# Token embeddings in runs between front steps, slot map and tree operands on 128 rows, and a later issue of expert weights

## The chip, the cores and the metric

The kernel runs on one core of one Trainium2 chip. The metric is the device time in microseconds of one execution of the whole program. In the profile PE is TensorE (matmuls), DVE is VectorE, ACT is ScalarE, POOL is GpSimd, and SP is the engine that issues most of the DMAs.

## The reference

A small vision tower on 64 images of 96 x 96: patch embedding to 37 tokens of 192 features each (2368 tokens), then two layers. Each sub-layer takes a layer norm of h and adds its result to h.

```python
h = _L0_tok_ref(x, ...)                    # patches @ W + b, class token, positions
h = h + _L0_attn_ref(_layernorm(h), ...)   # mamba as a ratio of cumulative sums, 16 states
h = h + _L0_ffn_ref(_layernorm(h), ...)    # top-2 of 8 experts, silu(x Wg) * (x Wu) @ Wd
h = h + _L1_attn_ref(_layernorm(h), ...)   # mamba forward + backward, 16 states, + x
h = h + _L1_ffn_ref(_layernorm(h), ...)    # tree of 21 nodes: gelu of logits on a path @ W_out
```

In the first mamba, per state n (of 16) and channel (of 384): a suffix sum of delta * A, its exponential, a cumulative sum of delta * x * B times that exponential, divided by the exponential, times C. The routed experts work on slots: each token goes to two of eight experts.

## The kernel before

`build` runs, one after another: `preset` (a block of its own that loads the 128 x 128 identity `ident` and sets `eps_ln`, line 123), `ratio_phase` (names begin with `a_`), `expert_phase` (`s_` for the route stage, `e_` for the tile stage, `b_` for what both share), `mix_phase` (`c_`) and `tree_phase` (`d_`). A barrier of all engines stands between blocks. Each block writes one instruction stream per engine by hand; the order in the stream is the order of execution, and semaphores tie the streams together.

**Ratio phase.** The tokens are cut into 8 chunks of 8 images, 296 columns each; a chunk is a unit of the mamba. `front(0)` runs once ahead of the loop. It embeds all eight chunks (`f_tok(c)`: 12 matmuls of 128 x 96 by 288 columns, two halves of the features times six pieces of the patch; `tokens(c)` on DVE adds positions into `h_all`) and, between them, makes the layer norm and projections of unit 0: `f_mean`, `cent`, `norm_sq`, `f_var`, `keep_var` (copies the variance out of PSUM), `norm_z` on POOL, then `f_xi` (input projection), `f_xpad`, `f_conv` (four taps as diagonal matmuls), `f_silu`, `f_gate`, `f_dbl`, `f_xdbl`, `f_dt`, `f_abs`, `logs`, `f_dx`, and the first B products on POOL. `main(x)` runs the 16 states (steps) of unit x: per step `decay` and `ratios` on ACT, the B product (line 1144) on POOL, on DVE a scan (line 1614), a multiply by the ratio and, for some, a product with C; on PE `add_up` sums the results of a state into the PSUM tile `ps_y` (lines 1207 and 1214 with the skip product). The projections of the next unit are spread over the steps of `main(x)`: conv at step 1, silu and gate at 4, dbl and xdbl at 6, dt at 7, abs at 8, logs at 9, norm of a later chunk at 8 to 11. The input chunks come through two buffers `xin[0]`, `xin[1]`.

**Expert phase.** The route stage finds each token's two experts and shares, counts with two matmuls (`ps_rank`, `ps_tot`) and numbers the slots. Then eight times, for 8 of 64 columns, DVE makes one-hot tables, `is_tile` (is the tile of this slot n, in two halves, one times the token's code and one times its share) and `is_row` (is the row n), on 74 rows, and `place(i)` on PE multiplies them into `ps_map` (8 matmuls, 16 passes of fp32). The finished map gives the index lists. SP meanwhile issues the 24 loads of the experts' weights (`load_w`, line 1815, 576 KB each). The tile stage then works on 44 tiles of 128 slots: POOL fetches rows by an indirect DMA (`e_zx`, line 2053), PE turns them (line 2086) and multiplies by gate, up and down weights of the tile's expert; PE waits for `s_ready`, which SP raises once the weights of a group have landed.

**Tree phase.** DVE finds the path of every token and makes a coefficient per node (`coefficients`); per chunk PE turns them (line 2359, 74 x 21 to 21 x 74), DVE copies them to `coef_t`, PE multiplies by `w_node` (line 2368), and DVE adds into `outc`, which has two buffers.

The functions that the diff touches, with what calls them:

## Time and profile before

| | us |
|---|---|
| median of 3 runs (lowest, highest) | 2168.56 (2165.94, 2168.61) |
| the profiled execution: its own time | 2168.39 |
| its span in the profile | 2166.5 |
| PE busy | 1752.0, 81% |
| DVE busy | 1524.1, 70% |
| POOL busy | 1396.7, 64% |
| ACT busy | 1154.1, 53% |

The profile is that of one execution. 1.9 of its time lie outside the span. Its times count from the start of the span. By the first instructions of each stage the front takes 0 to 111, the ratio units end at 747, the route stage runs to 801, the tile stage to 1176, the mix phase to 2129.5 and the tree to the end.

### The profile page before, as it was taken

The numbers are of one execution on the slowest core, as the hardware profiler recorded it, in microseconds if no ns is written. First come the engines' busy times: TensorE is split into PE (matmuls) and PEld (weight loads), VectorE is DVE, ScalarE is ACT, GpSimd is POOL, SyncE is SP. The second block draws the span as 40 slices with busy tenths as digits, with TensorE's granted clock in tenths as the row PEclk, the third lists the DMA queues.
The fourth block names the chain that finished last, engine by engine and source line by source line (L and its number), as shares of the span: only waits on it lengthen the run. The fifth ranks groups of instructions, "written<-read, shape, count | busy, mean of one in ns | idle before, by whom it ended". The sixth has DMA issues, their size and how long they took to land. (4 is left out here: it accounts for less than half of the span.)

```text
span 2166.5 us, 22293 instructions
## 1 busy us (share of the span) xinstructions
PE 1752.0 (81%) x6448; PEld 1116.4 (52%) x6449; DVE 1524.1 (70%) x1482; ACT 1154.1 (53%) x2475; POOL 1396.7 (64%) x726
## 2 busy tenths in 40 slices
PE   6787667677666569999996788988888888888876
PEld 4454344344333366777774555555555555555533
...
GB/s 131 123 56 36 90 57 52 81 57 54 79 57 38 52 248 72 24 25 24 25 24 93 118 91 91 91 91 90 90 90 90 73 84 89 83 89 90 91 34 34
...
## 3 DMA queue, kind: packets, MB, share of 16 engines
...
## 5 line engine op out<-in xcount | busy, mean ns | idle before, releaser
L421 POOL TENSOR_TENSOR c_val<-c_dx,c_rows 128x888 f32<-128x888 f32 x256 | 538.8, 2132 | 3.3 <-POOL c_dx L409 2.2
L500 PE MATMUL c_ps_y<-c_val,ident 128*128 128x444 f32 x1024 | 423.7, 560 | 22.3 <-DVE c_val L848 19.9
L843 DVE TENSOR_TENSOR_SCAN c_dec<-c_dec,c_val 128x888 f32<-128x888 f32 x192 | 385.0, 2005 | 57.5 <-ACT c_dec L744 49.6
L1614 DVE TENSOR_TENSOR_SCAN a_dec<-a_dec,a_val 128x888 f32<-128x888 f32 x128 | 257.5, 2011 | 79.6 <-ACT a_dec L1465 69.6
L500 PEld LDWEIGHTS c_ps_y<-c_val,ident 128*128 128x128 f32 x1024 | 198.8, 198 | 205.3 <-issue 161.0
L1207 PE MATMUL a_ps_y<-a_val,a_half_id 128*128 128x444 f32 x512 | 246.8, 628 | 49.4 <-DVE a_val L1626 43.1
L1144 POOL TENSOR_TENSOR a_val<-a_dx,a_rows 128x888 f32<-128x888 f32 x128 | 275.2, 2160 | 18.0 <-PE a_ps_y L1207 17.2
L1149 POOL TENSOR_TENSOR a_val<-a_val,a_rows 128x888 f32<-128x888 f32 x80 | 165.3, 2066 | 116.2 <-DVE a_val L1621 115.3
L1465 ACT ACTIVATE a_dec<-a_delta,a_m_a 128x288 f32<-128x288 f32 x384 | 172.1, 491 | 126.3 <-DVE a_dec L1544 125.7
L426 POOL TENSOR_TENSOR c_val<-c_val,c_rows 128x888 f32<-128x888 f32 x64 | 182.9, 2858 | 63.0 <-DVE c_val L843 61.0
L1477 ACT ACTIVATE a_ratio<-a_suffix,a_shift,a_half_a 128x296 f32<-128x296 f32 x384 | 213.0, 621 | 0.0
L848 DVE TENSOR_TENSOR c_val<-c_dec,c_rows 128x888 f32<-128x888 f32 x192 | 207.8, 1082 | 6.6
L2150 ACT ACTIVATE e_act_g<-e_ps_gu 128x384 f32<-128x384 f32 x88 | 43.2, 491 | 294.9 <-PE e_ps_gu L2096 294.9
L2168 DVE TENSOR_TENSOR e_hid<-e_act_g,e_ps_gu 128x384 f32<-128x384 f32 x88 | 48.8, 554 | 209.4 <-ACT e_act_g L2150 209.4
L1207 PEld LDWEIGHTS a_ps_y<-a_val,a_half_id 128*128 128x128 f32 x512 | 110.6, 221 | 161.9 <-issue 88.5
...
L843 DVE TENSOR_TENSOR_SCAN c_val<-c_side,c_val 128x888 f32<-128x888 f32 x64 | 170.4, 2702 | 0.0
L2096 PE MATMUL e_ps_gu<-b_w_gate,e_zxt 96*128 x352 | 129.8, 491 | 0.7 <-ACT e_zxt L2145 0.7
L2096 PE MATMUL e_ps_gu<-b_w_up,e_zxt 96*128 x352 | 129.2, 490 | 0.0
L741 ACT ACTIVATE c_dec<-c_zeros 128x24 f32<-128x24 f32 x192 | 36.2, 189 | 174.3 <-DVE c_val L848 167.0
L744 ACT ACTIVATE c_dec<-c_delta,c_mf_a 128x288 f32<-128x288 f32 x288 | 128.3, 487 | 0.0
L744 ACT ACTIVATE c_dec<-c_delta,c_mb_a 128x288 f32<-128x288 f32 x288 | 128.3, 486 | 0.0
...
## 6 DMA issues: line engine op xcount, KB each, us to landing
c_rows<-rows SPq DMA_DIRECT2D x128, 592.0 KB, 5.0
...
```

The source lines that it names most:

```text
L421: g.tensor_tensor(val[n % VALS][:, :, :], dx[x.buf][:, :, :], row(n, 0), ALU.mult).then_inc(s_val, 1)
L426: g.tensor_tensor(v, v, row(n, 1), ALU.mult).then_inc(s_cpool, 1)
L500: m = mm(ps_y[:, h, 0:YB], ident[:, :], v[:, h * YB:(h + 1) * YB], start=lead, stop=last)
L744: m = a(d[:, j * CI:(j + 1) * CI, rest], imgs(delta[x.buf][:, j, :])[:, :, rest], ACT.Exp, scale=x.b.a[:, at:at + 1])
L843: v_.tensor_tensor_scan(out, d, v, 0.0, ALU.mult, ALU.add).then_inc(s_scan, 1)
L848: v_.tensor_tensor(val[n % VALS][:, :, :], h, row(n, 1), ALU.mult).then_inc(s_cdir, 1)
L1144: g.tensor_tensor(val[n % VALS][:, :, :], dx[:, :, :], row(n, 0), ALU.mult).then_inc(s_val, 1)
L1207: m = mm(ps_y[:, h, 0:YB], half_id[:, :], v[:, h * YB:(h + 1) * YB], start=lead, stop=last)
L1465: m = a(d[:, j * CI:(j + 1) * CI, 1:SEQ], delta[x % 2][:, j, :, 1:SEQ], ACT.Exp, scale=b.a[:, at:at + 1])
L1477: m = a(imgs(r[:, j * CT:(j + 1) * CT]), suffix[x % 2][:, j, :, 1:SEQ1], ACT.Tanh, scale=half_a[:, at:at + 1], bias=shift[:, :])
L1614: v_.tensor_tensor_scan(d, d, flat(val[n % VALS][:, :, :]), 0.0, ALU.mult, ALU.add).then_inc(s_scan, 1)
L2096: m = mm(ps_gu[h][:, g_, 0:HH], zxt[i][:, kk, :], w[:, bass.ds(e, 1), kk, h * HH:(h + 1) * HH].rearrange("p a n -> p (a n)"), start=(kk == ...
```

## The change

**Start and front.** `preset` is gone; its load and memset go into the ratio phase. SP issues x0, `w_tok`, positions and class token first, under a semaphore of their own (`s_wt`), then x1, `ident` and the weights; PE starts on `s_wt` alone. `f_tok(c, lo, hi)` embeds a run of matmuls of a chunk. Runs of chunks 1 to 4 stand between the front steps, chunks 5, 6 and 7 in step 0 of unit 0, and chunks from 3 on are made in the banks of `ps_y`; the lead `add_up` waits for the last. In unit 0 the projections of unit 1 stand `LATE` = 2 steps later. The input buffers now share memory with `steps_1` (delta and suffix of the second buffer) and `work_gate`.

On PE, the start of the front before, and then after; `a_ps` and `a_dec` are PSUM banks, L1224 (L1235 after) is the embedding, L1194 (L1203) the mean or variance:

```order
L1224 MATMUL a_ps<-a_ratio,a_w_tok 96x288 [waits a_s_zero,a_s_x0,a_s_set,a_s_load]
L1224 MATMUL a_ps<-a_ratio,a_w_tok 96x288 x11
L1224 MATMUL a_dec<-a_ratio,a_w_tok 96x288 [waits a_s_x1]
L1224 MATMUL a_dec<-a_ratio,a_w_tok 96x288 x11
L1194 MATMUL a_ps<-h_all,mean_w 96x296 [waits a_s_tokh]
L1194 MATMUL a_ps<-h_all,mean_w 96x296
L1224 MATMUL a_dec<-a_ratio,a_w_tok 96x288 [waits a_s_x0]
L1224 MATMUL a_dec<-a_ratio,a_w_tok 96x288 x11
L1194 MATMUL a_ps<-a_before_sq,mean_w 96x296 [waits a_before_s_sq,a_before_s_cent]
L1194 MATMUL a_ps<-a_before_sq,mean_w 96x296
L1224 MATMUL a_dec<-a_ratio,a_w_tok 96x288 [waits a_s_tokh,a_s_x1]
```

```order
L1235 MATMUL a_ps<-a_steps,a_w_tok 96x288 [waits a_s_x0,a_s_wt]
L1235 MATMUL a_ps<-a_steps,a_w_tok 96x288 x11
L1235 MATMUL a_dec<-a_work_gate,a_w_tok 96x288 [waits a_s_x1]
L1203 MATMUL a_ps<-h_all,mean_w 96x296 [waits a_s_tokh,a_s_set]
L1203 MATMUL a_ps<-h_all,mean_w 96x296
L1235 MATMUL a_dec<-a_work_gate,a_w_tok 96x288 x4
L1203 MATMUL a_ps<-a_before_sq,mean_w 96x296 [waits a_before_s_sq,a_before_s_cent]
L1203 MATMUL a_ps<-a_before_sq,mean_w 96x296
L1235 MATMUL a_dec<-a_work_gate,a_w_tok 96x288 x7
L1252 MATMUL a_ps<-a_before_z,a_m_w_in 128x296 [waits a_before_s_z,a_before_s_kept,a_s_load]
```

Twelve matmuls of chunk 2 and of chunk 3 stood between mean, variance and mean; now four and seven of chunk 1 stand there, the input projection L1252 follows the variance of chunk 0, and the first wait is for two semaphores instead of four.

On PE, step 0 and 1 of unit 0 before, behind the input projection of unit 1 (L1240):

```order
L1257 MATMUL a_ps<-a_m_xpad,a_m_taps 128x296 [waits a_s_xpad]
L1257 MATMUL a_ps<-a_m_xpad,a_m_taps 128x296 x3
L1257 MATMUL a_ps<-a_m_xpad,a_m_taps 128x185 x4
L1257 MATMUL a_ps<-a_m_xpad,a_m_taps 128x111 x4
L1257 MATMUL a_ps<-a_m_xpad,a_m_taps 128x296 x4
L1207 MATMUL a_ps_y<-a_val,a_half_id 128x444 [waits a_s_cpool]
L1207 MATMUL a_ps_y<-a_val,a_half_id 128x444
L1214 MATMUL a_ps_y<-a_xc,a_m_skip 128x296
L1214 MATMUL a_ps_y<-a_xc,a_m_skip 128x148 x2
```

and after, behind the same projection (now L1252):

```order
L1235 MATMUL a_ps_y<-a_steps,a_w_tok 96x288 [waits a_s_tokh]
L1235 MATMUL a_ps_y<-a_steps,a_w_tok 96x288 x5
L1235 MATMUL a_ps_y<-a_work_gate,a_w_tok 96x288 [waits a_s_tokh,a_s_x1]
L1235 MATMUL a_ps_y<-a_work_gate,a_w_tok 96x288 x5
L1235 MATMUL a_ps_y<-a_work_gate,a_w_tok 96x288 [waits a_s_tokh]
L1235 MATMUL a_ps_y<-a_work_gate,a_w_tok 96x288 x5
L1218 MATMUL a_ps_y<-a_val,a_half_id 128x444 [waits a_s_tokh,a_s_cpool]
L1218 MATMUL a_ps_y<-a_val,a_half_id 128x444
L1225 MATMUL a_ps_y<-a_xc,a_m_skip 128x296
L1225 MATMUL a_ps_y<-a_xc,a_m_skip 128x148 x2
L1225 MATMUL a_ps_y<-a_xc,a_m_skip 128x296
L1269 MATMUL a_ps<-a_m_xpad,a_m_taps 128x296 [waits a_s_xpad]
```

Two chunks of embedding and the add-up, which waits for `a_s_tokh`, have come in front of the conv (L1257, now L1269); in the listing before the conv stands ahead of the first add-up.

**Route stage.** `is_row` and `is_tile` have 128 rows and are cleared once; POOL does both multiplies of `is_tile`; PE runs `WARM` = 24 matmuls of the identity ahead of `place(0)`. On DVE a part of the map before:

```order
L1924 TENSOR_TENSOR s_is_tile<-s_tile_f,s_steps 74x8x44 [waits s_s_r]
L1925 TENSOR_TENSOR s_is_tile<-s_is_tile,s_share 74x8x44 [waits s_s_r]
L1926 TENSOR_TENSOR s_is_tile<-s_is_tile,s_codes 74x8x44 [waits s_s_r]
L1927 TENSOR_TENSOR s_is_row<-s_row_f,s_steps 74x1024 [waits s_s_r]
L1924 TENSOR_TENSOR s_is_tile<-s_tile_f,s_steps 74x8x44
```

and after on DVE, and on POOL:

```order
L1982 TENSOR_TENSOR s_is_tile<-s_tile_f,s_steps 74x8x44 [waits s_s_r]
L1984 TENSOR_TENSOR s_is_row<-s_row_f,s_steps 74x1024
L1982 TENSOR_TENSOR s_is_tile<-s_tile_f,s_steps 74x8x44
L1984 TENSOR_TENSOR s_is_row<-s_row_f,s_steps 74x1024
L1982 TENSOR_TENSOR s_is_tile<-s_tile_f,s_steps 74x8x44 [waits s_s_map]
```

```order
L1883 MEMSET s_is_row 128x1024
L1884 MEMSET s_is_tile 128x704
L1883 MEMSET s_is_row 128x1024
L1884 MEMSET s_is_tile 128x704
L1886 MEMSET s_order 74x1 x8
L1887 MEMSET s_ones 74x74
L1896 TENSOR_TENSOR s_is_tile<-s_is_tile,s_share 74x8x44 [waits s_s_r,s_s_const]
L1896 TENSOR_TENSOR s_is_tile<-s_is_tile,s_codes 74x8x44 [waits s_s_pair]
```

The multiplies by share and code (L1925, L1926) have left DVE and stand on POOL as L1896, each behind a wait, and the memsets stand ahead of `s_order`, for which DVE waits at its first step.

**Tile stage.** The route stage issues 12 loads of weights (`EARLY` = 4 experts); the other 12 stand at the start of the tile stage. SP issues them there behind a wait for the first two fetches and ahead of the waits after which it raises `s_ready`. Before, nothing stood between the barrier release and those waits.

**Tree.** `w_node` and `coef_t` have 128 rows and are cleared by POOL; PE runs `WARM_TREE` = 40 matmuls of the identity first; `outc` holds all eight chunks.

The core of the diff:

```diff
-        preset(nc, t, ident, eps_ln)
...
+        LATE = 2
...
                 def front(self, f):
-                    for c in range(2, CHUNKS):
-                        load_x(c)
+                    load_x(2)
+                    load_x(3)
                     f_store(f)
                     for g in range(ROW_GROUPS):
                         f_rows(f, g)
+                        if g in (1, 3, 5, 7):
+                            load_x(4 + g // 2)
...
                 def front(self, f):
                     norm_z(before, 0)
                     f_dx(f)
-                    for n in range(B_AHEAD):
+                    b_product(f, 0)
+                    norm_z(before, 1)
+                    for n in range(1, B_AHEAD):
                         b_product(f, n)
-                    norm_z(before, 1)
...
                 if lead and x > 0:
                     pe.wait_ge(s_ty, x)
+                elif lead:
+                    pe.wait_ge(s_tokh, CHUNKS * 3)
...
+            def f_tok(c, lo=0, hi=DH * PK):
+                if lo == 0:
+                    pe.wait_ge(s_x[c % 2], c // 2 * 16 + 16)
+                for at in range(lo, hi):
+                    m_, k = at // PK, at % PK
+                    if k == 0 and c >= 4:
+                        pe.wait_ge(s_tokh, (c - 1) * 3 + 2 + m_)
+                    m = mm(tok_bank(c, m_), w_tok[:, k, m_ * DP:(m_ + 1) * DP], xin[c % 2][:, k, :],
+                           start=(k == 0), stop=(k == PK - 1))
+                    if k == PK - 1:
+                        m.then_inc(s_tok, 1)
...
                     f_tok(0)
-                    f_tok(1)
+                    f_tok(1, 0, 1)
+                    pe.wait_ge(s_set, 1)
                     f_mean(0)
-                    f_tok(2)
+                    f_tok(1, 1, 5)
                     pe.wait_ge(before.s_cent, 1)
                     f_var(0)
-                    f_tok(3)
+                    f_tok(1, 5, 12)
+                    pe.wait_ge(s_load, 16 * N_LOAD)
                     pe.wait_ge(before.s_kept, 1)
+                    f_xi(f)
                     f_mean(1)
-                    f_tok(4)
+                    pe.wait_ge(s_set, N_SET)
+                    pe.wait_ge(s_zero, 1)
+                    f_conv(f)
                     pe.wait_ge(before.s_cent, 2)
                     f_var(1)
-                    pe.wait_ge(before.s_kept, 2)
-                    f_xi(f)
-                    f_tok(5)
-                    f_conv(f)
-                    f_tok(6)
+                    f_tok(2, 0, 1)
                     f_gate(f)
-                    f_tok(7)
+                    f_tok(2, 1, 3)
                     f_dbl(f)
+                    f_tok(2, 3, 4)
+                    f_dt(f)
+                    f_tok(2, 4, 12)
+                    f_tok(3, 0, 3)
+                    pe.wait_ge(s_args, 2 * J)
                     f_mean(2)
+                    f_tok(3, 3, 12)
                     pe.wait_ge(before.s_cent, 3)
-                    f_dt(f)
-                    pe.wait_ge(s_args, 2 * J)
                     f_var(2)
+                    f_tok(4)
 
                 def main(self, x, tail, front):
+                    late = LATE if x == 0 else 0
                     for s in range(STATES):
                         for n in R_SUM_ORDER:
                             if tail is not None and R_SUM_SLOT[n] == s + STATES:
@@ -1336,6 +1355,7 @@
                                     skip(x)
                         if s == 0 and front is not None:
                             if x == 0:
+                                f_tok(5)
                                 pe.wait_ge(before.s_kept, 3)
                             elif x + 2 < UNITS:
                                 pe.wait_ge(before.s_kept, x + 3)
@@ -1344,16 +1364,19 @@
                             if x >= 3:
                                 pe.wait_ge(s_store, x - 2)
                             f_xi(front)
-                        if s == 1 and front is not None:
+                            if x == 0:
+                                f_tok(6)
+                                f_tok(7)
+                        if s == 1 + late and front is not None:
                             f_conv(front)
-                        if s == 4 and front is not None:
+                        if s == 4 + late and front is not None:
                             f_gate(front)
-                        if s == 6:
+                        if s == 6 + late:
                             if front is not None:
                                 f_dbl(front)
                             if x + 3 < UNITS:
                                 f_mean(x + 3)
-                        if s == 7 and front is not None:
+                        if s == 7 + late and front is not None:
...
                     tokens(0)
                     f_cent(0)
+                    rates()
+                    taps(0)
+                    taps(1)
+                    keep_var(before, 0)
+                    taps(2)
+                    negative()
                     tokens(1)
-                    keep_var(before, 0)
+                    f_cent(1)
+                    keep_var(before, 1)
                     tokens(2)
-                    f_cent(1)
-                    tokens(3)
-                    keep_var(before, 1)
-                    for c in range(4, CHUNKS):
-                        tokens(c)
                     f_cent(2)
-                    dve.wait_ge(s_tokh, CHUNKS * 3)
+                    dve.wait_ge(s_tokh, 9)
+                    dve.wait_ge(before.s_kept, 2)
                     clear(0)
                     clear(1)
+                    dve.wait_ge(s_zero, N_ZERO)
                     f_suffix(f)
-                    keep_var(before, 2)
+                    tokens(3)
 
                 def main(self, x, tail, front):
                     for s in range(STATES):
                         if s == 1 and tail is not None:
                             t_y(tail)
-                        if s == 8 and x + 3 < UNITS:
+                        if x == 0 and s == 1:
+                            keep_var(before, 2)
+                        if x == 0 and s in (2, 4, 6, 8):
+                            tokens(3 + s // 2)
+                        if s == 8 + (LATE if x == 0 else 0) and x + 3 < UNITS:
...
+            for i in range(2):
+                g.memset(is_row[i][:, :, :], 0.0).then_inc(s_order, 1)
+                g.memset(is_tile[i][:, :, :], 0.0).then_inc(s_order, 1)
             for e in range(EXPERTS):
                 g.memset(order[:, e:e + 1], float(e - EXPERTS)).then_inc(s_order, 1)
             g.memset(ones[:, :], 1.0).then_inc(s_order, 1)
 
+            share_of = share[:, :, :].rearrange("p g k -> p (g k)")
+            code_of = codes[:, :, :].rearrange("p g k -> p (g k)")
+            pool.wait_ge(s_const, 64)
+            for i in range(PARTS):
+                of = is_tile[i % 2][0:TP, :, :]
+                pool.wait_ge(s_r, SLOT_STEPS + 2 * i + 1)
+                for k, value in ((1, share_of), (0, code_of)):
+                    g.tensor_tensor(of[:, :, k * TILES:(k + 1) * TILES], of[:, :, 0:TILES],
+                                    value[:, i * PART:(i + 1) * PART].unsqueeze(2).broadcast_to([TP, PART, TILES]),
+                                    ALU.mult).then_inc(s_pair, 1)
+                    pool.wait_ge(s_pair, 2 * i + 2 - k)
...
+            for _ in range(WARM):
+                mm(ps_warm[:, 0:128], ident[:, :], ident[:, :], start=True, stop=True)
...
+            sp.wait_ge(s_x[0], 16)
+            sp.wait_ge(s_x[1], 16)
+            for e in range(EARLY, EXPERTS):
+                for tile, dram in ((w_gate, t["w_gate"]), (w_up, t["w_up"]), (w_down, t["w_down"])):
+                    sp.dma_start(tile[:, e, :, :], dram[e]).then_inc(s_w[2], 16)
             for i, n in enumerate((2, 2, EXPERTS - 4)):
                 sp.wait_ge(s_w[i], n * 3 * 16)
                 sp.sem_inc(s_ready, n)
...
+WARM = 24
+EARLY = 4
...
+        coef_t = [sb(f"coef_t{i}", [128, CT], F32) for i in range(2)]
+        outc = sb("outc", [DP, CHUNKS, DH, CT], F32)
...
+            g.memset(w_node[:, :], 0.0).then_inc(s_in, 1)
             for i in range(2):
-                sp.wait_ge(s_st[i], CHUNKS // 2 * 16)
+                g.memset(coef_t[i][:, :], 0.0).then_inc(s_in, 1)
...
+            for _ in range(WARM_TREE):
+                mm(ps_warm[:, 0:128], ident[:, :], ident[:, :], start=True, stop=True)
+            pe.wait_ge(s_in, 20)
...
+WARM_TREE = 40
```

## Rows read from the trace of the kernel before

**Rows 1.** Timeline, front and first scan: start, us, engine, line, operation, [idle <-releaser].

```profile
56.55 3.33 PE L1240 MATMUL a_ps<-a_before_z,a_m_w_in 96*128 96x296 f32 x16 [0.55 <-DVE a_rstds L1598]
...
91.84 1.30 ACT L1431 ACTIVATE a_ex<-a_ps,a_m_vec 128x296 f32<-128x296 f32 x3 [3.34 <-PE a_ps L1270]
...
103.42 6.08 POOL L1144 TENSOR_TENSOR a_val<-a_dx,a_rows 128x888 f32<-128x888 f32 x3
...
110.98 0.46 DVE L1598 COPY a_rstds<-a_ps 96x296 f32<-96x296 f32 x1 [9.34 <-POOL a_before_z L1154]
111.37 2.00 DVE L1614 TENSOR_TENSOR_SCAN a_dec<-a_dec,a_val 128x888 f32<-128x888 f32 x1
```

**Rows 2.** Timeline, VectorE: the suffix scans of units 0 and 7 (first and last).

```profile
99.59 2.06 DVE L1605 TENSOR_TENSOR_SCAN a_suffix<-a_keep,a_delta 128x912 f32<-128x912 bf16 x1 [9.53 <-POOL a_delta L1131]
...
647.61 3.65 DVE L1605 TENSOR_TENSOR_SCAN a_suffix<-a_keep,a_delta 128x912 f32<-128x912 bf16 x1
```

**Rows 3.** Timeline, the start: the first DMA issue (SPq) and the first matmul.

```profile
3.03 0.35 SPq L1061 DMA_DIRECT2D a_ratio<-in_x  x1
...
19.74 8.98 PE L1224 MATMUL a_ps<-a_ratio,a_w_tok 128*96 128x288 f32 x24 [19.74 <-DVE a_m_skip L1556]
```

**Rows 4.** Window: length, PE, PEld, DVE, ACT, POOL busy (count), PEclk, DMA share, GB/s.

```profile
5.00:6.00 1.00, 0.00 (x0) 0.00 (x0) 0.00 (x0) 0.00 (x0) 0.00 (x0) 1.00 0.95 401
```

**Rows 5.** Timeline, VectorE in unit 0: scans 6 and 8, then unit 1's first.

```profile
140.91 2.02 DVE L1614 TENSOR_TENSOR_SCAN a_dec<-a_dec,a_val 128x888 f32<-128x888 f32 x1 [8.94 <-POOL a_val L1144]
...
149.24 2.00 DVE L1614 TENSOR_TENSOR_SCAN a_dec<-a_dec,a_val 128x888 f32<-128x888 f32 x1
...
185.69 2.02 DVE L1614 TENSOR_TENSOR_SCAN a_dec<-a_dec,a_val 128x888 f32<-128x888 f32 x1
```

**Rows 6.** Groups by line, GpSimd: busy us, mean ns | idle before.

```profile
L1122 POOL MEMSET a_keep<- 128x888 bf16 x1 | 0.8, 842 | 0.0
```

**Rows 7.** Timeline, route stage: rank matmul, first tables, two parts, map read.

```profile
756.66 1.13 PE L1989 MATMUL s_ps_rank<-s_hit,s_below 74*74 74x256 f32 x2 [2.76 <-DMA s_spare<-in_spare]
...
766.33 0.52 DVE L1925 TENSOR_TENSOR s_is_tile<-s_is_tile,s_share 74x352 f32<-74x352 f32 x1
...
767.44 1.22 DVE L1927 TENSOR_TENSOR s_is_row<-s_row_f,s_steps 74x1024 f32<-74x1024 f32 x1
...
768.72 7.13 PE L1981 MATMUL s_ps_map<-s_is_tile,s_is_row 74*128 74x88 f32 x32 [6.73 <-DVE s_is_row L1927]
...
798.65 0.20 DVE L1937 SCALAR_TENSOR_TENSOR s_unused<-s_ps_map,s_spare 128x44 f32<-128x44 f32 x1 [2.83 <-PE s_ps_map L1981]
```

**Rows 8.** Timeline, TensorE early in the mix phase: identity passes at either clock.

```profile
1182.05 1.94 PE L481 MATMUL c_dec<-ident,c_val 128*96 128x128 f32 x8 [14.74 <-DVE c_val L799]
...
1205.05 1.04 PE L481 MATMUL c_dec<-ident,c_val 128*96 128x128 f32 x8
```

**Rows 9.** Windows of the map and of the tree.

```profile
766.00:802.00 36.00, 29.82 (x142) 29.59 (x142) 24.24 (x41) 1.58 (x4) 0.75 (x1) 0.50 0.88 241
2140.00:2166.50 26.50, 22.36 (x64) 10.97 (x64) 10.34 (x25) 0.00 (x0) 0.00 (x0) 0.50 0.23 70
```

**Rows 10.** Timeline, last weight loads (SPq), first fetch (POOL), first tile turned (PE).

```profile
787.73 0.43 SPq L1815 DMA_DIRECT2D b_w_gate<-in_w_gate  x1
...
793.72 0.43 SPq L1815 DMA_DIRECT2D b_w_down<-in_w_down  x1
...
801.25 1.15 POOL L2053 DMA_INDIRECT e_zx<-z_rows,b_source  x1 [52.87 <-POOLq L1728]
...
810.12 0.66 PE L2086 MATMUL e_ps_z<-ident,e_zx 128*96 128x128 f32 x2 [11.58 <-DMA e_zx<-z_rows,b_source]
```

**Rows 11.** DMA issues: KB each, median us from issue to landing.

```profile
e_zx<-z_rows,b_source POOLq DMA_INDIRECT x44, 2.7
```

**Rows 12.** Timeline, TensorE in the tree: first turn, a later chunk's product.

```profile
2140.49 1.15 PE L2359 MATMUL d_ps_t<-ident,d_coef_c 74*21 74x74 f32 x8 [11.31 <-DVE d_coef_c L2327]
...
2144.51 2.28 PE L2368 MATMUL d_ps_o<-d_coef_t,d_w_node 21*96 21x296 f32 x4
```

203 lines of the change are left out of this document (104 added, 99 removed).

## The prediction

> **What bounds the kernel now.** I read the profile in this order: the timeline of the first 190 us, one engine after another; the scans of each unit, to see how steady the loop is; then the windows and timelines of the two places where TensorE stands at the low clock with much to do, the slot map and the tree; last, the start of the tile stage. The first scan of unit 0 starts at 111.37 [rows 1]. Before it VectorE scans nothing: the front is one chain, in which the program waits for nine loads, then embeds all eight chunks on TensorE between the steps of unit 0's own projections. From unit 1 on the loop is steady: the first suffix scan starts at 99.59 and the last at 647.61, seven units of 78.3 us [rows 2], and nothing in the change touches units 1 to 7, the 44 tiles after their start, or the 16 mix units. So the time can move in four places only: the start, unit 0, the map with the tile start behind it, and the tree.
>
> **The start, ahead of the first matmul.** TensorE's first pass starts at 19.74, while the first DMA is issued at 3.03, behind a block that loads the identity and a barrier [rows 3]. The changed program issues it about 2.3 earlier (0.7) and waits for x0, w_tok and two small tables only, 1.5 MB. DMA moved 401 GB/s in the window of 5 to 6 [rows 4], some 1 us after the first issue; I add 1 to the first bytes, 1 of ramp, 3.2 for the rest at that rate and 0.9 to land, estimates from the same loads before: the first pass starts at 6.8 (6.3 to 8.5).
>
> **The front, step by step.** Durations are those of the same steps before, all in the front's timeline (the last of them in [rows 1]). Tokens of chunk 0: 8.98, at the low clock for most of it [rows 3], to 15.7. VectorE adds positions 0.6, mean 1.2, centring 0.8, square 0.7, to 19.2; the variance stands behind a run of chunk 1 and is out at 20.7; copy 0.5, logarithm 0.5, exponential 0.5, product on GpSimd 1.4 with its gaps, to 23.9. Then f_xi 3.33 [rows 1], xpad 0.9, conv 6.30, silu 1.3, gate 3.2, its silu 0.9, dbl 1.7, xdbl 0.4, dt 1.8 and the gaps: 44.6 for the first Abs. What follows is not touched: from Abs at 91.84 to the first B product at 103.42 is 11.6 [rows 1], and 2.05 to its end: the scan can start at 58.4. It started at 111.37, since VectorE also stood in keep_var(2) until 110.98, behind three B products and norm_z(1) [rows 1]; the change puts that copy behind the first scan and norm_z(1) behind the first product. The front gains **53.0**. Of eight embeddings five leave it wholly or lie in gaps of TensorE: where it waited for ScalarE and VectorE, pieces of 1 to 9 passes stand now. A piece of that size that is late costs at most 1 us at each of some six places, which is my upper bound for the term.
>
> **Unit 0 pays some of it back.** Tokens 5, 6 and 7 are embedded in the first step of unit 0, their additions on VectorE stand in steps 2, 4, 6 and 8, and the first add-up on TensorE now waits for the last of them, as tokens 3 to 7 use its banks. Behind that wait stand on TensorE: all add-ups of y, the skip product, and the conv, gate, dbl and dt of unit 1. Before, conv stood ahead of the add-ups, and scan 8 started at 149.24, 37.9 behind scan 0 [rows 5]; this holds one stall of 8.94 [rows 5]. Now eight steps go unhindered by the projections, six of 3.24 and two of 4.35 = 28.1; copy 0.5; four token additions, 1.0 each with both halves; their copies meet GpSimd's products, some 3 in all: the last is done 35 behind the scan, at 93.5. Then a chain: add-up 0.8, skip 1.7, conv 6.3, two silus 1.3, three add-ups 2.5, gate 3.2, silu 0.9, a table load 1.3, decay 1.4 with its gaps = 18.5, and 2 more where TensorE's clock fell while it waited: scan 8 of unit 0 is released at 114. VectorE stands still for most of these 20 us. From scan 8 to unit 1's first scan took 185.69 − 149.24 = 36.5 [rows 5], and the same steps remain: unit 1 starts at **150.5** instead of 185.69. Unit 0 is longer by 17.8, the two terms together are **−35.2**. The bounds: −40, if the silus and the gate hide behind products not yet used up, −30, if the projections of unit 1 also hold its ratios back.
>
> **The map.** Four memsets of 128 rows stand ahead of VectorE's first step in the route stage. GpSimd clears 128x888 of bf16 in 842 ns [rows 6]; by elements 1024 and 704 columns are 0.97 and 0.67, twice, 3.3 (6.6 if by bytes). The rank matmul waited 2.76 for a constant from memory [rows 7], which takes in 2.3 of it: +1.0 (to +3.9). Then 48 passes of the identity: 0.24 at the low clock and 0.13 at the full one, from 8 passes in 1.94 and in 1.04 [rows 8]; they stand behind rows(2) and end near 771, where place(0) would be ready anyhow. What they are to bring: in 766 to 802 TensorE is 83% busy at a granted clock of 0.50, 1.2 GHz [rows 9]. Two parts of the map, 32 passes, take 7.13 [rows 7], 0.22 each; at 2.4 GHz a part of 16 is 1.9 instead of 3.5. But then VectorE and GpSimd decide. A part needs 0.52 for each multiply and 1.22 for is_row on VectorE [rows 7]; the multiplies move to GpSimd, where three products of 888 columns take 6.08 [rows 1], by columns 0.80 for 352, 0.9 with its start. Were both free to overlap, a part would take about 1.9. They don't seem to be: the suffix scan takes 2.06 alone and 3.65 where a GpSimd product runs beside it [rows 2]. So a part takes is_tile 0.5 + is_row 1.2 + two multiplies of 0.9 = 3.5, less what falls in gaps, 3.1 to 3.5, and TensorE, busy for 1.9 of it, falls back. The last part was read at 798.65 [rows 7]; I expect 797.5, **−1** (−10 to +4).
>
> The Trainium skill's page "SBUF — State Buffer", section "SBUF: two separate sides", has the rule beside this: VectorE with two inputs in SBUF and GpSimd take their shared ports one at a time, for whole instructions. The pair of scans agrees. By that rule the move of the multiplies to GpSimd gains nothing, which is the sum above; without it the map would be 10 faster, the rival below.
>
> **The tile start.** The first fetch is issued at 801.25, its rows are turned at 810.12 [rows 10]: 8.9, where the median of the 44 fetches is 2.7 [rows 11], since the weights of the last experts fill the queues. The change issues those 12 behind both first fetches. But SP then signals the first experts' weights as ready only after 12 issues, which take 793.72 + 0.43 − 787.73 = 6.4 [rows 10]. Fetches land 4.2 behind the issue, +0.4, +6.4: TensorE's gate product starts 11.0 behind instead of 10.2. **+0.8** (−1 to +4). The weights themselves are wanted by about the 22nd tile, 170 us later; 7 MB take 20 us.
>
> **The tree.** From 2140 on the clock is 0.50 [rows 9]; a chunk is 0.68 + 2.28 of TensorE [rows 12], 2.83 with overlap, and TensorE is the bound. The 80 identity passes start with the stage at 2129.6 and take 12 at mixed clock, to 2141.5, where the turn of chunk 0 started at 2140.49 [rows 12]: +1.0. At full clock a chunk takes TensorE 1.5 and VectorE 1.4 with gaps between: 1.65. 2141.5 + 2.5 + 7 x 1.65 + 0.8 + the last store of 2.8 = 2159.2, against 2166.5: **−7.2** (−4 to −8.5). The memsets ahead of the gelu are hidden: w_node's load lands where before. outc for all chunks takes no time.
>
> **The sum** against the profiled execution: 2168.4 − 35.2 − 1 + 0.8 − 7.2 = 2125.8; the median of the runs is 2168.56, the same within 0.2, so **2126**.
>
> **Rivals.** (B) VectorE and GpSimd don't hold each other up in the map, since 74x352 with a broadcast operand isn't the scan's form: a part takes 1.9 to 2.3, the map ends 10 earlier, −10 instead of −1: 2117. For it: the slow scans stood beside larger products. (C) The identity passes don't lift the clock where they stand, or it is lost again before it pays. For it: the map's 74-row passes kept TensorE 83% busy and the clock didn't move [rows 9], so being busy is not enough. Against: the passes of the change use all 128 rows, and such ones in the mix phase went from 1.94 to 1.04 for 8 [rows 8]. Then the tree is +6.7 instead of −7.2, the map +3.5 instead of −1: 2144. By the Trainium skill's "TensorE: Matmul & The Clock Gate", section "What's actually happening", the clock follows how busy the engine has lately been, by which the map would have had its full clock before the change too; the window of 766 to 802 disagrees, at 83% and 0.50. (D) Unit 0 costs 10 more: TensorE's clock is low through the projections, and VectorE's token additions read PSUM while it waits. 2136. (E) Slower than before: the late projections of unit 1 shift every later unit, as each unit's front is made in the unit before. If units 1 to 7 each carried a stall like unit 0's instead of the usual one, by 9.6 more (18.5 less 8.94 [rows 5]), that is 7 x 9.6 = 67: 2193. It decides from 43 / 7 = 6.1 a unit. Against it: the two late steps stand in unit 0 alone, and later units have room to be on time, as ScalarE is busy 53% of the span.
>
> **Chances.** The forecast .56, B .20, C .11, D .10, E .03. The range must take in D and B with their own spread and comes up to C: 2108 to 2144. Faster by over 0.2%, about 4 us and what a measurement of this kernel can tell from none, is every case but E: .96; same .01; slower .03.
>
> **What will show it.** First token matmul at 6.8 and scan 0 at 58; scan 0 of unit 1 at 150, behind a stall of near 20 us in front of scan 8 of unit 0 (D: at 160); later units still 78.3 apart (E: 84 or more). In the map: granted clock above 0.5 for a few us behind the identity passes, then low again; multiplies on GpSimd of 0.9 that lengthen is_row from 1.2 to 2 or more (B: both at their own length and a clock near 1.0; C: 0.50 throughout). The gate product of tile 0 some 11 behind the first fetch. The tree: clock 1.0 and a chunk every 1.65 (C: 0.50 and 2.83). Wrong would be a front whose scan starts later than 64, which no term here provides for, or a transfer of the inputs that are spread over unit 0 which lands late.

## The result, and the profile after

The changed kernel takes 2130.76 us (median of 4 runs, 2129.77 to 2134.29) against 2168.40 before; the ratio is 0.9832 (95% interval 0.982 to 0.9845). The prediction was 2126 in a range of 2108 to 2144: 42.6 us off were forecast, 37.6 were measured. The profiled execution took 2129.77 with a span of 2127.9, so its spans can be compared stage by stage. Read from the timelines of both kernels:

| stage, by its first instructions | before | after | change | forecast |
|---|---|---|---|---|
| start to scan 0 of unit 0 | 111.4 | 59.8 | -51.6 | -53.0 |
| unit 0, scan 0 to scan 0 of unit 1 | 74.3 | 103.3 | +29.0 | +17.8 |
| to scan 0 of unit 7 | 479.0 | 476.3 | -2.6 | 0 |
| to the read of the map | 134.0 | 129.4 | -4.6 | -1 |
| to the gate product of tile 0 | 12.8 | 13.1 | +0.3 | +0.8 |
| to the first step of the tree | 1318.3 | 1318.8 | +0.5 | 0 |
| tree, to the end of the span | 36.7 | 27.1 | -9.6 | -7.2 |

Six of the seven rows came out within 4 us of the forecast. The large miss is unit 0, 11 longer than forecast; three smaller gains elsewhere (2.6, 3.6 and 2.4 more than forecast) hide most of it. That the total came so close is in good part luck. These are the rows of VectorE's timeline in the first two units after the change (start, us, engine, line, operation, idle time before and what ended it), which answer to [rows 1, 5]:

```profile
59.78 2.00 DVE L1649 TENSOR_TENSOR_SCAN a_dec<-a_dec,a_val 128x888 f32<-128x888 f32 x1
...
66.56 8.12 DVE L1601 COPY h_all<-a_posb 96x16 f32<-96x16 f32 x1
...
75.33 2.00 DVE L1649 TENSOR_TENSOR_SCAN a_dec<-a_dec,a_val 128x888 f32<-128x888 f32 x1
...
100.06 0.17 DVE L1601 COPY h_all<-a_posb 96x16 f32<-96x16 f32 x1
...
100.12 0.81 DVE L1605 TENSOR_TENSOR h_all<-a_ps_y,a_posb 96x288 f32<-96x288 f32 x2
123.37 2.02 DVE L1649 TENSOR_TENSOR_SCAN a_dec<-a_dec,a_val 128x888 f32<-128x888 f32 x1 [22.44 <-ACT a_dec L1489]
...
163.08 2.02 DVE L1649 TENSOR_TENSOR_SCAN a_dec<-a_dec,a_val 128x888 f32<-128x888 f32 x1
```

Two things stand out. A copy of 16 columns takes 8.12, where the same copy at 100.06 takes 0.17, and scan 8 waits for 22.44. GpSimd's timeline over the long copy is full:

```profile
66.53 2.04 POOL L1157 TENSOR_TENSOR a_val<-a_val,a_rows 128x888 f32<-128x888 f32 x1
68.55 2.08 POOL L1152 TENSOR_TENSOR a_val<-a_dx,a_rows 128x888 f32<-128x888 f32 x1
70.56 2.08 POOL L1157 TENSOR_TENSOR a_val<-a_val,a_rows 128x888 f32<-128x888 f32 x1
72.57 2.08 POOL L1152 TENSOR_TENSOR a_val<-a_dx,a_rows 128x888 f32<-128x888 f32 x1
```

The copy ends at 74.68, with the fourth of these products (74.65), and not between two of them. TensorE stood still beside it, and its timeline shows what stands behind the last token addition:

```profile
8.11 8.81 PE L1235 MATMUL a_ps<-a_steps,a_w_tok 128*96 128x288 f32 x24 [8.11 <-DMA a_clsb<-in_clsb]
...
75.18 7.70 PE L1235 MATMUL a_ps_y<-a_work_gate,a_w_tok 128*96 128x288 f32 x24 [9.52 <-DVE h_all L1605]
...
92.38 6.03 PE L1235 MATMUL a_ps_y<-a_work_gate,a_w_tok 128*96 128x288 f32 x24 [0.60 <-DVE h_all L1605]
101.08 1.94 PE L1218 MATMUL a_ps_y<-a_val,a_half_id 128*128 128x444 f32 x4 [2.67 <-DVE h_all L1605]
102.82 3.16 PE L1225 MATMUL a_ps_y<-a_xc,a_m_skip 128*128 128x296 f32 x8
105.78 6.35 PE L1269 MATMUL a_ps<-a_m_xpad,a_m_taps 128*128 128x296 f32 x32
111.96 4.63 PE L1218 MATMUL a_ps_y<-a_val,a_half_id 128*128 128x444 f32 x12
116.43 3.23 PE L1252 MATMUL a_ps<-a_before_z,a_m_w_in 96*128 96x296 f32 x16
```

The rows of the map and of the tile start that answer to [rows 7, 10]:

```profile
741.64 1.21 DVE L1984 TENSOR_TENSOR s_is_row<-s_row_f,s_steps 74x1024 f32<-74x1024 f32 x1
...
743.80 1.79 DVE L1984 TENSOR_TENSOR s_is_row<-s_row_f,s_steps 74x1024 f32<-74x1024 f32 x1
...
768.85 0.20 DVE L1994 SCALAR_TENSOR_TENSOR s_unused<-s_ps_map,s_spare 128x44 f32<-128x44 f32 x1 [3.83 <-PE s_ps_map L2039]
```

```profile
744.58 1.64 POOL L1896 TENSOR_TENSOR s_is_tile<-s_is_tile,s_share 74x352 f32<-74x352 f32 x1
746.30 0.77 POOL L1896 TENSOR_TENSOR s_is_tile<-s_is_tile,s_codes 74x352 f32<-74x352 f32 x1
```

```profile
744.65 1.99 PE L2039 MATMUL s_ps_map<-s_is_tile,s_is_row 128*128 128x88 f32 x16 [2.25 <-POOL s_is_tile L1896]
...
765.06 3.69 PE L2039 MATMUL s_ps_map<-s_is_tile,s_is_row 128*128 128x88 f32 x16 [0.74 <-DVE b_tile_expert L1990]
774.29 0.66 PE L2151 MATMUL e_ps_z<-ident,e_zx 128*96 128x128 f32 x2 [5.55 <-DMA e_zx<-z_rows,b_source]
781.98 2.92 PE L2161 MATMUL e_ps_gu<-b_w_gate,e_zxt 96*128 x4 [7.03 <-SPq L2111]
```

And the windows (length, busy time of PE, PEld, DVE, ACT and POOL, granted clock, DMA share, GB/s) of the map without its last part, and of the tree behind its identity passes, which answer to [rows 9]:

```profile
744.60:765.00 20.40, 15.08 (x126) 14.10 (x126) 15.08 (x16) 1.58 (x4) 17.96 (x14) 0.99 0.92 262
...
2112.30:2124.20 11.90, 11.11 (x66) 6.50 (x64) 9.07 (x21) 0.00 (x0) 0.00 (x0) 1.00 0.38 113
```

The clock went from 0.50 to 0.99 in the map and to 1.00 in the tree, and in the map it held with TensorE busy for 15.08 of 20.40 only. The last part of 16 passes took 3.69 again: the clock fell just before it. In the tile stage the rows of tile 0 are turned 2.83 behind the first fetch (8.87 before), and then the gate product waits 7.03 for SP.

### The profile page after: what moved, and what is told of

The parts are those of the page before. It is cut to its first block and busy times, and to the rows that moved or that the text cites. A ratio compares the mean times of both kernels' runs of the same rounds, so it can differ in the third digit from the quotient of the medians.

```text
span 2127.9 us, 22554 instructions
## 1 busy us (share of the span) xinstructions
PE 1736.7 (82%) x6576; PEld 1111.7 (52%) x6577; DVE 1534.9 (72%) x1466; ACT 1153.6 (54%) x2475; POOL 1422.0 (67%) x749
## 5 line engine op out<-in xcount | busy, mean ns | idle before, releaser
L1218 PE MATMUL a_ps_y<-a_val,a_half_id 128*128 128x444 f32 x512 | 241.5, 618 | 44.2 <-DVE a_val L1661 37.5
L1489 ACT ACTIVATE a_dec<-a_steps,a_m_a 128x288 f32<-128x288 f32 x192 | 86.2, 491 | 64.2 <-DVE a_dec L1572 63.9
L1489 ACT ACTIVATE a_dec<-a_delta,a_m_a 128x288 f32<-128x288 f32 x192 | 86.0, 492 | 62.1 <-DVE a_dec L1572 61.9
```

The lines of the kernel that those rows point to most:

```text
L1218: m = mm(ps_y[:, h, 0:YB], half_id[:, :], v[:, h * YB:(h + 1) * YB], start=lead, stop=last)
L1489: m = a(d[:, j * CI:(j + 1) * CI, 1:SEQ], delta[x % 2][:, j, :, 1:SEQ], ACT.Exp, scale=b.a[:, at:at + 1])
```

## The experiments

All edits are made to the changed kernel. My theories on unit 0: **P**, the copies wait for GpSimd; **K**, TensorE's clock and idle time behind the last addition; and, for what is left, the order of the instructions on ScalarE. They are read by stage first, since from scan 0 of unit 1 to scan 0 of unit 7, where no edit touches anything, some profiles took 475 to 476 us and others 481; where a kernel has more than one execution, its median is given. The four kernels with a single run all had 481 there, so their whole times stand some 5 high. Unit 0 varies too: the seven profiles whose unit 0 has the same code as the changed kernel's took 61.9 to 64.5 from scan 0 to scan 8 (63.6 in the profile above) and 101.6 to 104.2 in all.

**Copies out of unit 0.**

```diff
-                v_.tensor_copy(h[:, :, :, 0:1],
...
+                if c < 3:
+                    v_.tensor_copy(h[:, :, :, 0:1],
...
+                    late_h = h_all[:, :, 3 * CT:CHUNKS * CT].rearrange("p m (i t) -> p m i t", t=SEQ)
+                    v_.tensor_copy(late_h[:, :, :, 0:1], posb[:, :, 0:1].unsqueeze(2).broadcast_to(
+                        [DP, DH, (CHUNKS - 3) * CI, 1])).then_inc(s_set, 1)
```

> The class-token columns of chunks 3 to 7 are copied once in the front, by one instruction, instead of in steps 0 to 8 of unit 0 (in the changed kernel these five copies of 16 columns took 1.97, 8.12, 1.80, 0.17 and 0.17 us beside products on GpSimd). Theory P (unit 0 is long because these copies wait for GpSimd's products on the shared ports, and each holds back the token additions and so the next embedding on TensorE): scan 2 of unit 0 starts 8 us earlier relative to scan 0, the last token addition comes some 9 earlier (92 instead of 101), unit 1's first scan 7 to 9 earlier, the whole 2122 to 2124. Theory K (the length is TensorE's low clock and idle time between embedding and projections, not the copies): the last token addition moves by 2 at most, since the embeddings wait for each other anyway, and the whole stays at 2129 to 2131.

Measured: 2119.48 (2117.08 to 2124.12), ratio to before 0.9789 (0.9771 to 0.9807). Scan 0 to scan 8 takes 53.9 instead of 63.6, scan 8 to unit 1 the same 39.7. VectorE:

```profile
57.89 2.02 DVE L1651 TENSOR_TENSOR_SCAN a_dec<-a_dec,a_val 128x888 f32<-128x888 f32 x1 [1.19 <-POOL a_val L1152]
...
65.64 2.00 DVE L1651 TENSOR_TENSOR_SCAN a_dec<-a_dec,a_val 128x888 f32<-128x888 f32 x1
...
90.17 0.82 DVE L1606 TENSOR_TENSOR h_all<-a_ps_y,a_posb 96x288 f32<-96x288 f32 x2
111.75 2.02 DVE L1651 TENSOR_TENSOR_SCAN a_dec<-a_dec,a_val 128x888 f32<-128x888 f32 x1 [20.76 <-ACT a_dec L1489]
```

Scan 2 is 7.8 behind scan 0 and not 15.6, and the last addition starts 32.3 behind it and not 40.3. P holds: the copies hold unit 0 up by 8.1, up to that addition. The other 1.7 of the 9.7 is not theirs. The stall behind the addition is 20.76 here and was 22.44, but it is 20.76 as well in the run without identity passes (below), whose unit 0 still has the copies:

```profile
122.07 2.02 DVE L1649 TENSOR_TENSOR_SCAN a_dec<-a_dec,a_val 128x888 f32<-128x888 f32 x1 [20.76 <-ACT a_dec L1489]
```

There the first add-up and the skip product took 1.73 and 1.66, in the changed kernel's profile above 1.94 and 3.16: TensorE's clock in this place differs between executions of the same code. The whole came 3 below P's 2122 to 2124.

**The conv ahead of the first add-up.**

```diff
                                 f_tok(6)
                                 f_tok(7)
-                        if s == 1 + late and front is not None:
+                                f_conv(front)
+                        if x > 0 and s == 1 and front is not None:
                             f_conv(front)
```

> In unit 0 the conv of unit 1 is issued on TensorE right behind the embedding of chunk 7, ahead of the first add-up with its wait for the last token addition; nothing else moves. In the changed kernel TensorE waits there for 2.67 us, and the add-ups and the skip product behind it run at 0.39 to 0.49 us a pass. Theory K (the chain behind the wait is long because the clock fell in that gap): with the conv in the gap the clock holds, the first add-up takes 0.8 instead of 1.94, the skip product 1.7 instead of 3.16, each later run of 12 add-up passes 2.5 instead of 4.6; scan 8 comes 6 to 8 earlier (116 instead of 123.4), the whole 2122 to 2125. Theory W (only the order matters, the clock stays as it is): the conv of 6.35 leaves the chain, but the skip and add-ups enter it in front of the gate product, so scan 8 comes 2 to 3 earlier and the whole is 2127 to 2129.

Measured: 2127.08 (2124.24 to 2130.19), ratio 0.9822 (0.9805 to 0.9838); scan 0 to scan 8 59.9, 3.7 less. TensorE:

```profile
97.48 6.30 PE L1269 MATMUL a_ps<-a_m_xpad,a_m_taps 128*128 128x296 f32 x32
103.62 1.65 PE L1218 MATMUL a_ps_y<-a_val,a_half_id 128*128 128x444 f32 x4
105.11 1.66 PE L1225 MATMUL a_ps_y<-a_xc,a_m_skip 128*128 128x296 f32 x8
106.61 4.63 PE L1218 MATMUL a_ps_y<-a_val,a_half_id 128*128 128x444 f32 x12
```

Scan 8 fell between my two numbers, and the rows say why. The first add-up is now 1.65 and not 1.94, the skip product 1.66 and not 3.16, 1.8 in all. But twelve add-up passes take 4.63 at the full clock as well: K had taken for a slow clock what is the price at the full one. The stall in front of scan 8 went from 22.44 to 17.85. Against the 20.76 of two runs that had the full clock there with the conv in its old place (no identity passes; ready count ahead), 2.9 of this is the conv's, which fills the gap of 2.67; that it also keeps the clock up is not shown, as those runs kept it without. The last addition came 0.9 later here, which is why 3.7 are left.

**The decays of states 8 and 9 ahead of the silus.**

```diff
+                            if s == 4 + late and x == 0:
+                                decay(0, s + 2)
+                                decay(0, s + 3)
                             if s == 4 + late:
                                 f_silu(front, lambda: [ratios(x, n) for n in early])
...
-                        if s + 2 < STATES:
+                        if x == 0 and s in (4 + late, 5 + late):
+                            pass
+                        elif s + 2 < STATES:
                             decay(x, s + 2)
```

> In unit 0 ScalarE makes the decays of states 8 and 9 ahead of the silus of unit 1, for which it waits until 112 in the changed kernel; nothing else moves. There scan 8 is released at 123.4 by that decay, 22.4 after VectorE's last work. Theory S (the stall of 22.4 is ScalarE's order: two decays that were ready stand behind the silus of a late conv): scan 8 starts at 105, with its B product, scan 9 at 116 to 120, behind its ratio, and scan 10 at 124 instead of 131.7; unit 1 starts 5 to 8 earlier, the whole 2122 to 2126. Rival F (the end of unit 0 is set by the projections of unit 1, not by its scans): scans 8 to 11 come earlier but wait again behind, and unit 1's first scan moves by 2 at most, the whole 2128 to 2131.

Measured: 2125.20 (2124.14 to 2129.56), ratio 0.9816 (0.9793 to 0.984). VectorE:

```profile
104.55 2.02 DVE L1654 TENSOR_TENSOR_SCAN a_dec<-a_dec,a_val 128x888 f32<-128x888 f32 x1 [4.72 <-POOL a_val L1152]
114.03 1.08 DVE L1661 SCALAR_TENSOR_TENSOR a_val<-a_ratio,a_dec 128x888 f32<-128x888 f32 x1 [7.47 <-ACT a_ratio L1501]
...
125.67 0.77 DVE L1618 TENSOR_TENSOR a_before_z<-h_all,a_ps 96x592 f32<-96x592 f32 x1 [6.03 <-PE a_ps L1203]
```

Scan 8 comes 45.9 behind scan 0 instead of 63.6, but unit 1 only 3.6 earlier. The order on ScalarE made the stall of 22.44 in front of scan 8, but most of the 17.7 that it gives is taken by the next waits, for the ratios and for the mean of chunk 3 on TensorE. Both theories are right in part.

**The ready count ahead of the last loads.**

```diff
+            for i, n in enumerate((2, 2)):
+                sp.wait_ge(s_w[i], n * 3 * 16)
+                sp.sem_inc(s_ready, n)
             sp.wait_ge(s_x[0], 16)
...
-            for i, n in enumerate((2, 2, EXPERTS - 4)):
-                sp.wait_ge(s_w[i], n * 3 * 16)
-                sp.sem_inc(s_ready, n)
+            sp.wait_ge(s_w[2], (EXPERTS - 4) * 3 * 16)
+            sp.sem_inc(s_ready, EXPERTS - 4)
```

> SP raises the ready count for the first four experts before it issues the last twelve weight loads, not behind them. In the changed kernel the rows of tile 0 are turned at 774.29 and the gate product starts at 781.98, with 7.03 of idle time put down to SP. My theory (the product waits for nothing but that signal): it starts 1.3 behind the turn, as before the change, and the whole is 6 to 7 less, 2123 to 2125. Rival (the weights of the first experts or the second fetch are late as well, or the tiles behind are then held by the loads that now run beside them): the product starts earlier, but tile 43 ends less than 3 earlier, 2127 to 2130.

Measured: 2122.67 (2121.06 to 2126.49), ratio 0.9803 (0.9786 to 0.9819). TensorE:

```profile
772.69 0.66 PE L2153 MATMUL e_ps_z<-ident,e_zx 128*96 128x128 f32 x2 [5.60 <-DMA e_zx<-z_rows,b_source]
774.02 2.92 PE L2163 MATMUL e_ps_gu<-b_w_gate,e_zxt 96*128 x4 [0.67 <-ACT e_zxt L2212]
```

The gate product starts 4.2 behind the fetch instead of 10.5, and from it to the last product of tile 43 it is 353.3 instead of 353.9: the loads beside the first tiles cost nothing. My theory holds.

**The map on 74 rows, with the identity passes.**

```diff
-                    m = mm(ps_map[:, 0:2 * TILES], is_row[i % 2][:, n, :], is_tile[i % 2][:, n, :],
+                    m = mm(ps_map[:, 0:2 * TILES], is_row[i % 2][0:TP, n, :], is_tile[i % 2][0:TP, n, :],
```

> The 128-row tables and their clearing stay, but the map's matmuls read 74 of the 128 rows, as before the change; the 48 identity passes ahead stay too. Theory R (what holds the clock is how many rows work, beside the time TensorE is busy): the granted clock falls back to 0.50 a few us behind the identity passes, a part of 16 passes takes 3.5 again, and the map is read some 4 to 6 later relative to its first matmul (30 instead of 24.2); whole 2134 to 2136. Theory B (the passes lift the clock, and busy time alone holds it): 24 us from the first matmul to the read as in the changed kernel, no change in the whole, 2129 to 2131.

Measured: 2138.31 in one run; first matmul to read 29.4 instead of 24.2. Windows:

```profile
750.00:756.00 6.00, 5.09 (x31) 5.00 (x31) 3.17 (x3) 0.00 (x0) 4.99 (x5) 0.73 1.05 315
...
756.00:780.00 24.00, 23.63 (x113) 23.20 (x112) 10.21 (x15) 1.58 (x4) 12.15 (x10) 0.50 0.49 140
```

The clock falls in the first 6 us and stays down with TensorE busy all the time. The map loses 5.2, theory R holds. Of the whole, another 5 lie in units 1 to 6, which the edit doesn't touch.

**No identity passes.**

```diff
-WARM = 24
+WARM = 0
...
-WARM_TREE = 40
+WARM_TREE = 0
```

> No identity passes, neither ahead of the map nor in the tree; the 128-row operands stay. Theory A (the passes are what lifts the clock; without them the kernel's own passes run at 1.2 GHz as before): first matmul to read of the map 29 to 30 (24.2), a tree chunk 2.83 (1.45), the whole 2140 to 2146. Theory R (how many rows work is what counts: with 128 rows the map's and the tree's own passes lift the clock themselves within a few us): the map takes 24 to 27 from first matmul to read, the tree's first chunk or two run at 2.83 and the later ones at 1.45, and since the tree doesn't wait for 12 us of identity passes it loses 1 to 3 only: whole 2130 to 2134.

Measured: 2139.04 in one run; map 30.2 from first matmul to read, tree 29.2 from its first step to the end of the span instead of 27.1. A window of the map:

```profile
748.00:779.00 31.00, 30.14 (x142) 29.74 (x142) 13.28 (x18) 1.58 (x4) 17.20 (x15) 0.50 0.61 178
```

The tree's passes:

```profile
2119.98 2.29 PE L2445 MATMUL d_ps_o<-d_coef_t,d_w_node 128*96 128x296 f32 x4
...
2124.41 1.18 PE L2445 MATMUL d_ps_o<-d_coef_t,d_w_node 128*96 128x296 f32 x4
```

Here the two places part. In the tree theory R holds: the third chunk's product already takes 1.18. In the map theory A holds: 30.14 of 31 us busy, with all 128 rows, and the clock stays at 0.50. In the map both halves of the edit are needed, the passes to lift the clock and the rows to hold it: it took 29.9 before the change, 29.4 with the passes alone and 30.2 with the rows alone.

**The tree's product on 21 rows, with the identity passes.**

```diff
-                    m = mm(ps_o[i][0:DP, m_, 0:CT], w_node[:, m_ * DP:(m_ + 1) * DP], coef_t[i][:, :],
+                    m = mm(ps_o[i][0:DP, m_, 0:CT], w_node[0:NODES, m_ * DP:(m_ + 1) * DP], coef_t[i][0:NODES, :],
```

> The tree's product reads 21 rows of w_node and coef_t instead of 128, as before the change; the clearing and the 80 identity passes stay. Theory R (rows hold the clock): the granted clock falls back to 0.50 some us behind the identity passes and most chunks take 2.83, so the last output comes 19 to 22 behind the first turn instead of 11.9, the whole 2137 to 2141. Theory B (the identity passes alone give the gain, the rows none): 1.45 a chunk as in the changed kernel, the whole 2129 to 2131.

Measured: 2143.74 in one run; from the first turn to the last output's addition 19.6 instead of 11.9. TensorE:

```profile
2120.23 1.23 PE L2445 MATMUL d_ps_o<-d_coef_t,d_w_node 21*96 21x296 f32 x4
...
2121.76 2.28 PE L2445 MATMUL d_ps_o<-d_coef_t,d_w_node 21*96 21x296 f32 x4
```

The clock is lost after two chunks. So of the tree's gain the rows carry 8, the identity passes 2.

**The multiplies of the map back on VectorE.**

```diff
-                    g.tensor_tensor(of[:, :, k * TILES:(k + 1) * TILES], of[:, :, 0:TILES],
...
-                tt(of[:, :, 0:TILES], spread(tile_f, i, TILES), steps_b(TILES), ALU.is_equal).then_inc(s_r, 1)
+                step(tt(of[:, :, 0:TILES], spread(tile_f, i, TILES), steps_b(TILES), ALU.is_equal))
+                step(tt(of[:, :, TILES:], of[:, :, 0:TILES], spread(share[:, :, :].rearrange("p g k -> p (g k)"), i, TILES), ALU.mult))
+                step(tt(of[:, :, 0:TILES], of[:, :, 0:TILES], spread(codes[:, :, :].rearrange("p g k -> p (g k)"), i, TILES), ALU.mult))
```

> The two multiplies of each part of the map are back on VectorE, as before the change; the 128-row tables, their clearing and the identity passes stay. In the changed kernel a pair of parts took 5.9 us (is_row 1.21 and 1.79, GpSimd's multiplies 1.62, 1.10 or 0.77). Theory P (VectorE and GpSimd hold each other up, so the move to GpSimd is worth next to nothing): VectorE needs 0.52 x 3 + 1.22 = 2.8 a part, so a part still takes 2.8 to 3.0 and the map is read 23 to 25 behind its first matmul (24.2 in the changed kernel), the whole 2128 to 2132. Rival (the two engines do share the work): a part takes 3.5 or more, since TensorE waits longer and its clock falls back, read at 28 or later, the whole 2134 or more.

Measured: 2132.98 in one run, 21.7 from first matmul to read. VectorE and the window:

```profile
751.26 1.22 DVE L1974 TENSOR_TENSOR s_is_row<-s_row_f,s_steps 74x1024 f32<-74x1024 f32 x1
...
754.07 1.22 DVE L1974 TENSOR_TENSOR s_is_row<-s_row_f,s_steps 74x1024 f32<-74x1024 f32 x1
```

```profile
749.00:771.50 22.50, 17.30 (x142) 15.96 (x142) 20.71 (x33) 1.58 (x4) 0.00 (x0) 1.00 0.85 244
```

A part takes 2.81 and is 0.14 shorter than with both engines; the clock also lasts through the last part, which takes TensorE 2.02 and not 3.69. The move to GpSimd costs 2.5, some 1 by the parts and the rest by that last one. This is theory P, and the map is even shorter than its 23 to 25.

**Three edits, six edits, and the changed kernel beside them.**

> The changed kernel itself, as the measure for the two beside it on the same chip: 2128 to 2132, and units 1 to 7 in 476 or in 481 us by the scans, the two lengths that the runs so far have shown without any edit there.

> Three edits together: the class-token copies in the front, the conv ahead of the first add-up, the ready count ahead of the last weight loads. If they are independent, their terms add up: scan 0 to scan 8 of unit 0 63.6 - 9.7 - 3.7 = 50.2, the tile start 6.4 earlier, the whole 19 to 22 below the changed kernel. If copies and conv lie on the same wait (the last token addition), the conv is worth less once the copies are gone: 16 to 18 below.

> The three edits of the kernel beside it and three more: decays 8 and 9 ahead of the silus, the map's multiplies on VectorE, 72 identity passes in the tree instead of 80. If they add up: another 3.6 in unit 0, 2.5 in the map and 0.7 in the tree, 7 below the kernel with three. If the decays stood only in the shadow of the late conv and add-ups, which the other edits shorten, theirs falls to 0 to 2 and the kernel is 3 to 5 below.

| kernel | median (lowest, highest) | ratio to before (95%) |
|---|---|---|
| changed kernel again | 2134.16 (2129.37, 2138.09) | 0.9853 (0.9836, 0.987) |
| three edits | 2113.66 (2109.52, 2115.08) | 0.9753 (0.9739, 0.9767) |
| six edits | 2105.56 (2104.06, 2106.13) | 0.9718 (0.9705, 0.9731) |

The changed kernel again came 2 above the 2132 that I had as its upper end, and 32 below the kernel before it, not 38. From the gate product of tile 0 to the tree, where no kernel here differs, its profile took 1321.5 and those of the other two 1318.5 and 1318.0.

With three, scan 0 to scan 8 takes 51.0, so copies and conv add up: 50.2 was expected, and with the terms taken apart as above it is 63.6 - 8.1 - 2.9 - 1.7 = 50.9. With six, unit 0 takes 87.1 against 90.7 with three, the decays' 3.6 in full; the map takes 21.7, and the tree 26.4 instead of 27.1. In front of scan 8 VectorE now waits for a B product, whose buffer the late add-ups free:

```profile
98.58 2.02 DVE L1657 TENSOR_TENSOR_SCAN a_dec<-a_dec,a_val 128x888 f32<-128x888 f32 x1 [7.36 <-POOL a_val L1152]
```

The kernel with six edits is faster than both: 60 below the kernel before, 29 below the change beside it, of which some 3 may be that longer stage.

## Why the prediction was right or wrong

**The start** was forecast with a first matmul at 6.8 and came at 8.11, 1.3 late. The small class-token table, the fourth DMA issued, landed last, at 8.05 (issued at 2.15, 5.9 to land); w_tok had landed at 6.2. The chain behind it took 51.7 to the first scan, as forecast (51.6), though two of its terms were off and cancelled. "What follows is not touched" took Abs to the first B product as 11.6 and the product as 2.05; they were 9.8 and 3.69, since the suffix scan, 3.80 and not 2.06, now stands beside the B product.

**Unit 0** is the step that failed: "+17.8" was +29.0. Its mechanism, a stall in front of scan 8 behind the last token addition, is there (22.44; "near 20" was forecast); three of its sizes were off. First, "their copies meet GpSimd's products, some 3 in all": the four copies behind scan 0 took 8.12 + 1.80 + 0.17 + 0.17 = 10.3 (a fifth, 1.97, ended ahead of it), and 8.1 is what unit 0 lost by them up to the last addition, by the run without them. I had priced a meeting by one product, where this copy waited for four that were ready one behind the other. The last addition ended 41.1 behind scan 0 and not 35. Second, the chain: "add-up 0.8" and "three add-ups 2.5" are 1.65 and 4.63, at the full clock too. Its terms as written add up to 19.4 and not to 18.5, unless the silus are taken as hidden beside the add-ups, as they were. With the full clock the chain took 20.8 in the two runs named above, where I had 18.5. My 2 for a falling clock were near: 22.4 in the profile above. Third, from scan 8 to unit 1 I took 36.5, since "the same steps remain"; it was 39.7 in every run with the copies, the conv or neither moved. These are the two suffix scans of unit 1, before and after:

```profile
174.63 2.08 DVE L1605 TENSOR_TENSOR_SCAN a_suffix<-a_keep,a_delta 128x912 f32<-128x912 bf16 x1
```

```profile
150.63 3.46 DVE L1640 TENSOR_TENSOR_SCAN a_steps<-a_keep,a_steps 128x912 f32<-128x912 bf16 x1
```

The suffix scan is 1.4 longer, VectorE's waits for ScalarE's decays are 4.8 (1.71 and 3.10) where they were 3.7 (3.51 and 0.15), and the centring of a later chunk (0.7) has moved behind scan 8: together the 3.3. The centring moves by `LATE` in the edit itself; that `LATE` is also the cause of the other two was not tried.

The Trainium skill's "SBUF — State Buffer", section "SBUF: two separate sides", says that whichever of a GpSimd operation and a VectorE operation with two SBUF inputs or in a two-port mode starts first has the shared ports for its whole length. The traces agree in the map (is_row 1.21 or 1.79, the multiply 0.77 or 1.64). The copy of 8.12 fits this only in part: taken as one in a two-port mode, which no run here shows it to be, it would wait for one product of 2.04 to 2.08, and it spans four, so VectorE didn't get its turn between them. The copies of 1.97 and 1.80 ended with a product too, within 0.1.

**Units 1 to 6**, from scan 0 of unit 1 to scan 0 of unit 7, were forecast unchanged and came 2.6 shorter. (The "78.3" a unit counts unit 0 in; by the scans they were 79.8 a unit before and 79.4 after.) In twelve profiles of kernels with the same code there they took 474.9 to 476.3 six times and 481.1 six times (479.0 before). The spread goes with TensorE's clock under one small product, the one that makes the delta of the next unit and for which ScalarE waits: it takes 1.80 at the full clock (1.00) and 3.38 at the low one (0.50). Here it is in unit 1 of the changed kernel and of the kernel with three edits:

```profile
199.38 1.80 PE L1282 MATMUL a_ps<-a_xdbl,a_m_w_dt 12*128 12x296 f32 x8 [2.39 <-DVE a_before_z L1613]
```

```profile
184.76 3.38 PE L1282 MATMUL a_ps<-a_xdbl,a_m_w_dt 12*128 12x296 f32 x8 [1.98 <-DVE a_before_z L1616]
```

Over units 1 to 6 these products add up to 14.1 to 14.7 in the six short profiles, 18.7 in the six long ones and 17.3 in the kernel before. So the 2.6 goes with the clock, and no run shows it as a gain of the edit; what sets the clock in one unit and not in another is open. The step "no change" holds within that spread alone, and it is the largest uncertainty of the whole.

**The map** gained 5.7 from first matmul to read where I had the clock fall back at once. I was right that VectorE and GpSimd hold each other up (a part took 2.95 in place of my 3.1 to 3.5) and wrong on what that does: with all rows in use the clock held at 0.99, busy for 74% of the time. Ahead of the map, the memsets cost 0.7 by the rank matmul's place, 1.0 was forecast; the first map matmul came 1.1 later, and the other 0.4 is not traced. **The tile start** was right in size (+0.3 for +0.8) and in cause: the run with the ready count ahead gives 6.3. **The tree** came 2.4 better: 1.5 a chunk and not 1.65, and the identity passes hold the first turn up by 0.7, by the run without them, where I had 1.0.

**The rivals.** B (a map 10 faster) is out, the engines do block each other. C is out for the change as made, but half of it is true of the map: 128 rows alone don't lift the clock there. D (unit 0 costs 10 more, 2136) is what happened in unit 0 by its size; its own mechanism, the low clock, made 1.7 of the chain, which the forecast had in its 2. Of the 11 more, the late last addition is 6, the copies above all, the chain 2 and the way from scan 8 to unit 1 3. E is out.
